# Softmax sums of six attentions: the reciprocal on VectorE instead of logarithm and exponential on ScalarE, with a new sequence of pieces

**Trace summary.** The page is one execution under the profiler, slowest core; times in us unless marked ns, Lnnn a source line. Parts: engine busy times, 40 slices in busy tenths (PEclk is TensorE's granted clock), DMA queues, the critical chain, the costliest instruction groups (busy, mean ns, idle before and its releaser), DMA issues.

```text
span 2373.6 us, 78154 instructions
## 1 busy us (share of the span) xinstructions
PE 2194.4 (92%) x31356; PEld 1748.5 (74%) x31356; DVE 1941.4 (82%) x4304; ACT 1996.9 (84%) x4419; POOL 841.1 (35%) x1006
## 2 busy tenths in 40 slices
PE   6988999999999999999999999999999999999876
PEld 5766777777787777777777777777777777787654
DVE  5787888888888888889888888888888888888763
ACT  4887888888988889988889988888888888998864
POOL 2233433334343333333333343333333333334321
PEclk9999999999999999999999999999999999999996
DMA  4011111111111111111110111111111111111100
GB/s 157 32 43 36 37 39 43 38 34 41 42 40 46 46 43 38 37 41 41 40 44 32 48 53 43 37 46 32 42 41 48 41 37 37 39 40 35 39 24 26
DMA packets 116736, 100.82 MB, mean 42 GB/s; under 512 B 24416, under 2 KB 111392, under 8 KB 116000
## 3 DMA queue, kind: packets, MB, share of 16 engines
q1 hardware_dynamic: 113936, 95.37, 12.3%
q10 hardware_dynamic: 2448, 0.45, 0.1%
HBM read 28.55 MB, written 4.29 MB: 14 GB/s over the span
## 4 chain that ended last, share of the span: by engine, by line
PE 50%; ACT 26%; DVE 17%; issue 3%; DMA 1%; POOL 1%; SPq 0%; DVEq 0%; ACTq 0%; POOLq 0%
PE psum L828 11%; PE psum L805 8%; PE psum L870 7%; PE psum L855 6%; PE psum L886 5%; DVE mx L1075 4%; ACT wide L996 4%; ACT xn L968 4%; DVE wide L1077 4%; ACT wide L1429 3%; PE psum L900 3%; PE psum L839 3%; ACT L1429 2%; ACT L905 2%; PE psum L959 2%
## 5 line engine op out<-in xcount | busy, mean ns | idle before, releaser
L1051 POOL TENSOR_SCALAR km<-kT,konst 128x256 f32<-128x256 f32 x384 | 357.2, 942 | 412.6 <-ACT kT L910 198.9
L996 ACT ACTIVATE wide<-psum 128x1024 f32<-128x1024 f32 x384 | 386.4, 1017 | 47.0 <-PE psum L870 44.7
L1075 DVE TENSOR_REDUCE mx<-psum 128x16 f32<-128x1024 f32 x320 | 388.9, 1215 | 45.0 <-PE psum L855 43.4
L870 PE MATMUL psum<-konst,wide 128*128 128x128 f32 x3072 | 399.5, 275 | 17.6 <-DVE wide L1077 14.4
L1077 DVE TENSOR_TENSOR wide<-psum,mx 128x1024 f32<-128x1024 f32 x320 | 391.7, 1224 | 11.0
L870 PEld LDWEIGHTS psum<-konst,wide 128*128 128x128 f32 x3072 | 346.1, 141 | 63.2 <-DVE wide L1077 31.3
L1084 POOL TENSOR_TENSOR qT<-wide 128x256 f32<-128x256 f32 x192 | 152.2, 794 | 644.9 <-ACT wide L1019 610.8
L950 POOL TENSOR_SCALAR wide<-x,mv,rstd 128x128 f32<-128x128 f32 x256 | 206.0, 812 | 383.1 <-ACT rstd L933 377.0
L828 PE MATMUL psum<-xn,layer 128*128 128x256 f32 x1152 | 300.1, 394 | 20.2 <-ACT xn L968 17.0
L968 ACT ACTIVATE xn<-psum,table 128x64 f32<-128x64 f32 x896 | 287.6, 407 | 21.6 <-PE psum L959 19.3
L828 PEld LDWEIGHTS psum<-xn,layer 128*128 128x128 f32 x1152 | 207.2, 193 | 70.8 <-ACT xn L968 30.5
(11 more groups left out here) (157 smaller groups left out, 4151.4 us busy)
## 6 DMA issues: line engine op xcount, KB each, us to landing
wide<-wide SPq DMA_DIRECT2D x384, 128.0 KB, 2.1
wide<-probs_by_expert SPq DMA_DIRECT2D x32, 384.0 KB, 3.4
km<-kT SPq DMA_DIRECT2D x384, 32.0 KB, 1.8
x<-in_x_dram SPq DMA_DIRECT2D x32, 128.0 KB, 2.4
ctx<-in_ctx_dram SPq DMA_DIRECT2D x32, 128.0 KB, 2.3
out_dram<-x SPq DMA_DIRECT2D x32, 128.0 KB, 2.1
layer<-in_layer_dram SPq DMA_DIRECT2D x2, 896.0 KB, 6.9
layer<-in_layer_dram SPq DMA_DIRECT2D x1, 1280.0 KB, 10.4
```

Of the source, the lines that this page charges most:

```text
L870: ins = pe.transpose(b[:, p, t:t + 128], G.ss[:, 2 * c + rr, a:a + 128], ident)
L996: act.activation(G.pT[:, c].rearrange("k p h q -> k p (h q)"), two_banks(name), ACT.Exp, scale=SCALE)\
L1051: pool.tensor_scalar(G.km[:, j, :], G.kT[:], konst[:, K_OWN + j:K_OWN + j + 1], None, ALU.mult)\
L1075: dve.tensor_reduce(top, heads(s), AX_X, ALU.max).then_inc(*tick("dve", ("max", G.n, tag, c)))
```

**Starting point.**

- time, median of 3: 2374.42 us (2373.03 to 2380.22)
- profiled execution: 2375.34 us, span 2373.6 us
- TensorE busy: 2194.4 us, 92%
- VectorE busy: 1941.4 us, 82%
- ScalarE busy: 1996.9 us, 84%
- GpSimd busy: 841.1 us, 35%
- chain that ended last, shares of the span: TensorE 50%, ScalarE 26%, VectorE 17%, issue 3%, DMA 1%, GpSimd 1%

**Computes.**

```
def _attn(q, k, v):
    scale = 1.0 / math.sqrt(HEAD_DIM)
    scores = jnp.einsum('bqhd,bkhd->bhqk', q, k) * scale
    w = jax.nn.softmax(scores, axis=-1)
    out = jnp.einsum('bhqk,bkhd->bqhd', w, v)
    B, Lq = (out.shape[0], out.shape[1])
    return out.reshape(B, Lq, D_MODEL)
...
xn = _adaln(x, noise_emb, ln1_w, ln1_b)
qkv = xn @ qkv_w.T
q, k, v = jnp.split(qkv, 3, axis=-1)
sa = _attn(_rope(q), _rope(k), v) @ sa_out_w.T
x = res + sa
```

**Patch.** The piece `rec` of each attention moves from ScalarE to VectorE. Before, ScalarE took the logarithm of the 128x256 sums in place and then the exponential of its negative; now VectorE runs one `reciprocal` in place over the same tile, which waits for the same DMA. Both tables, `PLACES` and `SPOTS`, are replaced as a whole, so nearly every piece has another place in the order and other PSUM banks; the assumed cost of the piece goes from 0.77 to 0.35. No other instruction is added or removed. The diff shows two rows of the tables and all that isn't a table.

```diff
 PLACES = {
...
-    "rec3s": "697 883 1101 1374 1624 1895 2155 2417 2683 2946 3207 3472 3731 3989 4258 4515 4779 5058 5307 5567 5826 6092 6367 6628 6894 7155 7414 7672 7958 8154 8306 8338",
+    "rec3s": "706 881 1107 1362 1624 1884 2152 2418 2676 2939 3209 3468 3731 3990 4255 4516 4777 5049 5309 5570 5835 6102 6360 6623 6887 7153 7413 7675 7951 8158 8300 8347",
...
 SPOTS = {
...
-    "3x o": "0 0 4 3 3 7 4 2 4 6 5 3 0 2 3 0 2 4 5 5 4 6 5 3 6 7 1 2 1 0 3 1",
+    "3x o": "1 0 5 0 7 3 0 3 6 5 5 5 5 0 6 3 1 4 1 5 0 5 2 5 7 2 7 0 2 6 1 0",
...
-        def act_reciprocal(act, G, tag):
+        def dve_reciprocal(dve, G, tag):
 
             total = G.parted[:, 1, :]
-            act.wait_ge(parted[G.stream], 32 * copies(G, tag))
-            act.activation(total, total, ACT.Ln).then_inc(*tick("act", ("ln sum", G.n, tag)))
-            act.wait_ge(*done("ln sum", G.n, tag))
-            act.activation(total, total, ACT.Exp, scale=-1.0).then_inc(*tick("act", ("rec", G.n, tag)))
+            dve.wait_ge(parted[G.stream], 32 * copies(G, tag))
+            dve.reciprocal(total, total).then_inc(*tick("dve", ("rec", G.n, tag)))
...
-            put(G, "rec" + tag, "act", 0.77, lambda act: act_reciprocal(act, G, tag), "part" + tag, table=EXP_TABLE)
+            put(G, "rec" + tag, "dve", 0.35, lambda dve: dve_reciprocal(dve, G, tag), "part" + tag)
             put(G, "oT" + tag, "pool", POOL_ADD, lambda pool: pool_mix(pool, G, tag), "rec" + tag)
```

**Predicted.** The prediction took VectorE to become the bound: 340.61 us plus 59 us or more of reciprocals per 400, filled to 95%, stretches 2374 us to 2495 to 2575 us. It predicted 2530 us, range 2415 to 2640.

**Outcome.** The kernel now needs 6.8% more time.

The changed kernel takes 2538.53 us, the median of four runs (2532.81 to 2541.27), against 2373.73 us (2371.99 to 2380.22) in the same comparison. The ratio is 1.0684, 95% interval 1.0661 to 1.0708, so the change costs 6.8%; the medians lie 165 us apart.

The account below looks back on a forecast made before the run.

Parts of the forecast that it names:

- The duration: VectorE's reciprocal over 128x256: 166 + 254 x 6.5 = 1817 ns, or some 2.2 us with a base smaller by 3 ns.
- The lower figure: 1817 ns for one wide reciprocal on VectorE, adding 59 us so that VectorE needs 400 us of every 400.
- the upper: Some 2.2 us for one wide reciprocal on VectorE, which then needs 412 us of every 400.
- The other reading: The 13 ns are a fixed cost and a wide reciprocal takes about 0.35 us; chance of faster by over 0.3%: 0.2.
- VectorE becomes the engine that sets the pace: In the steady part, VectorE's 340.61 us of 400 rise to 400 or 412, passing TensorE's 379.70.
- how full VectorE can be: VectorE in the steady part can be filled to 95%, as TensorE was, so 400 us become 421 to 434.
- the same sum: VectorE's need per 400 us, divided by its fill, scales 2374 us: 5 to 8.5% more, 2495 to 2575 us.
- ScalarE's relief: 192 logarithms and 192 exponentials leave ScalarE, 159.4 us in all; worth little alone since ScalarE was not the fullest engine.
- a sequence laid out for 0.35 us: Maxima and subtractions queue behind late reciprocals on VectorE, leaning to the upper half of 2495 to 2575 us.
- The way to the other side: Wide reciprocal about 0.35 us, ScalarE's relief and new order shorten waits: 2345 us; chance of faster by over 0.3%: 0.2.

**Why the prediction held, and where a step of it failed.**

**The main cause: the length of one instruction.** A reciprocal over 128x256 elements takes 1739 ns on VectorE, 192 of them 333.3 us. With a `tensor_scalar` of 286 ns at the same place, in the same sequence and with the same banks, the kernel took 2327.8 us instead of 2538.5. So the reciprocal's length costs 211 us; the rest of the change gains 47 us on 2374.5, and the two together make the measured 165 us. In the sequence and banks of the kernel before, the reciprocal on VectorE took 2746.1 us and the `tensor_scalar` 2484.1 us, so its length costs 262 us there. The prediction was 2530 us, slower, with a range of 2415 to 2640 us.

**The duration was read from a tiny row: right in size, with luck.** The prediction took the 13 ns that a reciprocal of two elements needs over other small instructions (166 against 153 ns), read them as 6.5 ns per element and came to 1817 ns, or some 2.2 us. Measured were medians of 1743 ns for 256 elements and 944 ns for 128, so (1743 - 944) / 128 = 6.24 ns per element on top of about 145 ns. The lower figure was 4% too high; the upper was well off. The other reading, a fixed cost of 13 ns and 0.35 us for the wide one, was given a chance of one in five and is refuted. But the 13 ns were thin evidence. The 153 ns of the reduction were a mean, drawn down by some of its instructions (141 ns at least, median 158), and the trace before has another reduction of the same shape:

```profile
L1187 DVE TENSOR_REDUCE small<-small 128x2 f32<-128x6 f32 x32 | 5.1, 159 | 1.1
```

Against 159 ns the same reading gives 3.5 ns per element and 1055 ns for the wide reciprocal, an estimate; VectorE would then need 375 us of 400, less than the 95% to which the prediction let it be filled, and its sum would have shown no loss. That the slope came out so near is partly luck.

**VectorE becomes the engine that sets the pace.** That held: in the stretch from 400 to 800 us it was busy 367.1 us instead of 340.6, TensorE 362.1 instead of 379.7, and VectorE's share of the chain that ended last went from 17% to 51%. It is in the main the occupied queue and not the longer handing over: with the reciprocal moved behind a 286 ns instruction for which alone GpSimd waited, the kernel took 2537.9 us. That run had 192 instructions more on VectorE (20.6 us of busy time), which the shorter handing over may have paid for, so a small share of the 211 us can be its own. With a reciprocal of half the width it took 2387.5 us; the second half of the width added 149.4 us to VectorE's busy time and 151.0 us to the kernel's, one for one. But a full engine is not needed for that: in the old sequence the step from the short instruction to the reciprocal added 263.6 us to VectorE's busy time and 262 us to the kernel's, with VectorE busy only 337 and 345 of 400 us (the granted clock fell from 0.973 to 0.941, whose share is open).

**The step that was mis-sized: how full VectorE can be.** The prediction let it be filled to 95%, as TensorE was. It reached 366.1 us on average in each 400 between 400 and 2000 us, 91.5%, and 92% with the added short instruction. With the reciprocal in the old sequence it reached 86%, so the fill belongs to the sequence and not to the engine alone. With the measured 1.739 us (56 us per 400, 397 in all) and 91.5% the same sum gives 2374 x 397 / 366 = 2575 us.

**The step that failed: the new sequence got no term of its own.** The prediction said that ScalarE's relief alone is worth little, which no run separates, and let relief and sequence only lean the figure within its range. Together they are worth 47 us when the instruction is short (2327.8 us). The sequence counts for far more when the piece stays where a sequence doesn't expect it: the reciprocal on VectorE in the old sequence took 2746.1 us, 208 us above the changed kernel; the old sequence with a 286 ns instruction on VectorE took 2484.1 us; and the new sequence with ScalarE's two instructions took 2683.2 us. The prediction expected that a sequence laid out for 0.35 us would suffer from the long instruction, but never asked what the old one would do with the piece on another engine. The two misses, a fill too high and a gain too small, have opposite signs, and that is part of why 2530 lay so near 2538.5. The way to the other side, 2345 us with a short instruction, was 17 us above what such a kernel took.

**What stays open.** ScalarE's relief, the sequence and the shorter way to the product (0.29 us in place of 0.83) were not separated from each other in the 47 us, as relief without a new sequence made the kernel slower by 110 us. The order and the PSUM banks were always changed together. Nor was a sequence laid out for 1.74 us tried, so part of the 211 us may be a matter of the order.

**What to carry to other kernels.**

Before work moves to another engine, find what that engine pays for this operation at this width; a row with the same operation on two elements hinted at 1.8 us instead of 0.35 us, but a difference of 13 ns between small instructions is too thin to rest on, and a run with the wide instruction settles it. Then add it to the engine's busy time in a steady stretch: in the new sequence about half of the first 106 us were swallowed, up to a fill of 91%, and nothing beyond; in the old sequence nothing was swallowed even from 84% on. Slack in busy time is therefore no promise. And in a kernel whose queues run in a fixed order, test a moved instruction with a sequence made for it: the same short instruction meant 110 us lost in the old order and 47 us won in the new.

**What the runs showed of the hardware that was not expected.**

VectorE's reciprocal pays 6.24 ns for each fp32 element from SBUF to SBUF (944 ns at 128, 1743 ns at 256 elements per partition), while a `tensor_scalar` over the same 256 took a median of 286 ns, about a sixth of the time. The Trainium skill, page "VectorE: DVE Perf Modes", section "First, the fixed hardware budget", says that a reciprocal runs as an iterative divide on two of the eight slices with a repeat count of 8. At the 0.96 GHz that the same page gives under "Specifications", eight cycles for each element would be 8.3 ns and about 2.1 us for 256, an estimate by that page. The measured 6.24 ns are 6.0 such cycles, so the runs do not bear out eight cycles for each element.

The granted TensorE clock, averaged over a run, was lowest in the two slowest kernels: 0.941 of full speed with the reciprocal in the old sequence and 0.936 with ScalarE's pair in the new one, against 0.979 in the changed kernel, 0.973 with the short instruction in the old sequence and 0.990 with it in the new one. The stretches of the worst two show TensorE less busy as well (338 to 356 us of 400, where it was 386 to 389 us). TensorE's busy time for the same 31356 matmuls was 2303.8 and 2301.5 us in them, against 2177.0 us. How much of those kernels' time the clock takes was not measured.
